# TensorE's step in an attention loop, reordered: latent products behind the transposes, mask opening the score group

## What was changed

In a step of TensorE the latent products of tile n-2 move from the end of the step to the place right behind the transposes. The mask's product opens the accumulation of a score tile, over its last 128 columns, and the three score products follow; before, it closed it. The last score product now signals that the scores are there. Amounts of work, buffers and waits stay as they are.

```diff
                 dst = sBank[n % 2]
+                pe.matmul(dst[:, w - P:w], identb[:, :], mask[:, :], start=True, stop=False, skip_group_check=True)
                 for m, (a, k) in enumerate(((qh, kTh), (qh, kTl), (ql, kTh))):
-                    pe.matmul(dst[:, 0:w], a[u % 4][:, qt * P:(qt + 1) * P], k[:, b * S:b * S + w],
-                              start=(m == 0), stop=False)
-                pe.matmul(dst[:, w - P:w], identb[:, :], mask[:, :], start=False, stop=True).then_inc(s_S, 1)
+                    mm = pe.matmul(dst[:, 0:w], a[u % 4][:, qt * P:(qt + 1) * P], k[:, b * S:b * S + w],
+                                   start=False, stop=(m == 2), skip_group_check=True)
+                mm.then_inc(s_S, 1)
...
             def step(it, k, s):
                 n = SPI * k + s
                 transposes(it, n)
+                if n >= 2:
+                    times_latents(it, n - 2)
                 if n + 2 < NN:
                     scores(it, n + 2)
                 for kind, i in fillers(k, s):
                     fill[kind](it, i)
-                if n >= 2:
-                    times_latents(it, n - 2)
```

## What the kernel has to compute

```python
x = L0_attn_x                                   # (2, 512, 512)
xn = _layernorm(x, axis=-1)
# attention, 32 heads
q = _rms_norm(x @ wq_a.T, q_norm_w) @ wq_b.T
...
scores = (jnp.einsum('bshd,bthd->bhst', q_nope, k_nope) + jnp.einsum('bshd,btd->bhst', q_pe, k_pe)) * scale
causal = jnp.tril(jnp.ones((s, s), bool))
scores = jnp.where(causal[None, None], scores, jnp.finfo(scores.dtype).min)
probs = jax.nn.softmax(scores, axis=-1)
out = jnp.einsum('bhst,bthd->bshd', probs, v).reshape(b, s, NH * V_DIM)
s = out @ wo.T
# gate
g = _silu(_L0_ffn_ref(xn, ...))                 # base product, and LoRA products of the two best experts
x = x + s * g
```

## Baseline

| | |
|---|---|
| time, median of 3 runs | 595.66 us (595.35 to 595.66) |
| span of the profiled execution | 593.6 us |
| time of the profiled execution | no other record of it than its span |
| PE busy | 561.3 us, 95%, 4880 matmuls |
| PEld busy | 442.1 us, 74% |
| DVE busy | 398.3 us, 67% |
| ACT busy | 381.8 us, 64% |
| POOL busy | 370.1 us, 62% |
| chain that ended last | PE 85%, DVE 10%, issue 2%, ACT 2%, DMA 1% |

### Its profile

How to read it: one execution, slowest core, us unless ns; L and a number is a source line. 1 busy time by engine, 2 the same in 40 slices (tenths; PEclk the granted TensorE clock), 3 DMA queues, 4 the chain that set the end, 5 groups by cost and what they waited for, 6 DMA issues and landing times.

```text
span 593.6 us, 14460 instructions
## 1 busy us (share of the span) xinstructions
PE 561.3 (95%) x4880; PEld 442.1 (74%) x4880; DVE 398.3 (67%) x899; ACT 381.8 (64%) x1050; POOL 370.1 (62%) x317
## 2 busy tenths in 40 slices
PE   4888999999999999999999999999999999999854
PEld 4766777777777878787777877787878777877643
DVE  5987674487566766676567666766676657766777
ACT  3534564478567866787578757876687658856650
POOL 0546475367647774777657765785668657874365
PEclk9998999999999999999999999999999999999997
DMA  8530020032102310131013100320023001200043
GB/s 287 157 112 1 9 50 10 10 89 62 47 20 58 90 49 11 46 106 49 9 49 97 49 18 20 111 64 18 9 90 78 27 18 57 59 19 19 1 144 141
DMA packets 16156, 35.00 MB, mean 59 GB/s; under 512 B 3648, under 2 KB 4160, under 8 KB 16000
## 3 DMA queue, kind: packets, MB, share of 16 engines
q1 hardware_dynamic: 15696, 33.64, 19.5%
q10 hardware_dynamic: 432, 1.00, 0.4%
HBM read 24.53 MB, written 2.10 MB: 45 GB/s over the span
## 4 chain that ended last, share of the span: by engine, by line
PE 85%; DVE 10%; issue 2%; ACT 2%; DMA 1%; SPq 0%; ACTq 0%; DVEq 0%
PE bank L482 20%; PE bank L431 15%; PE bank L403 13%; PE bank L491 13%; PE bank L504 9%; PE bank L447 3%; PE bank L484 3%; PE bank L412 3%; PE bank L388 2%; PE bank L420 2%; PE bank L352 1%; PE bank L468 1%; DVE nmax L1031 1%; DMA xin<-in_x 1%; DVE xn L877 1%
## 5 line engine op out<-in xcount | busy, mean ns | idle before, releaser
L1031 DVE TENSOR_REDUCE nmax<-bank 128x1 f32<-128x128 f32 (+3 forms) x256 | 124.8, 488 | 145.1 <-PE bank L484 144.4
L653 ACT ACTIVATE probs<-bank,nmax 128x128 f32<-128x128 f32 (+3 forms) x256 | 135.4, 529 | 102.8 <-DVE nmax L1031 102.5
L790 POOL TENSOR_TENSOR ql<-q,qh 128x512 fp32r<-128x512 f32 x64 | 82.4, 1288 | 154.3 <-ACT qh L646 154.2
L662 ACT ACTIVATE probsTh<-bank 128x128 f16<-128x128 f32 (+3 forms) x256 | 110.6, 432 | 44.9 <-PE bank L491 44.7
L1038 DVE SCALAR_TENSOR_TENSOR probsTl<-bank,probsTh 128x128 f16<-128x128 f32 (+3 forms) x256 | 123.8, 484 | 9.4 <-ACT probsTh L662 8.3
L491 PE MATMUL bank<-ident,probs 128*128 128x128 f32 x640 | 120.4, 286 | 4.2 <-DVE probsTl L1038 2.2
L482 PE MATMUL bank<-kTh,qh 128*128 128x128 f32 (+3 forms) x256 | 100.9, 394 | 0.0
L504 PEld LDWEIGHTS bank<-ch,probsTh 128*128 128x128 f16 x640 | 59.7, 99 | 46.9 <-issue 33.4
L764 POOL TENSOR_TENSOR q<-q,CQ 64x512 f32<-64x512 f32 x61 | 78.1, 1281 | 9.9 <-DMA qs<-q 2.7
L504 PE MATMUL bank<-ch,probsTh 128*128 128x64 f16 x640 | 84.3, 195 | 0.0
L504 PE MATMUL bank<-ch,probsTl 128*128 128x64 f16 x640 | 83.0, 193 | 0.0
(11 more groups left out here) (136 smaller groups left out, 1142.7 us busy)
## 6 DMA issues: line engine op xcount, KB each, us to landing
Wbuf<-in_wp SPq DMA_DIRECT2D x16, 576.0 KB, 3.9
qs<-q SPq DMA_DIRECT2D x122, 64.0 KB, 2.0
Wbuf<-in_wp SPq DMA_DIRECT2D x16, 448.0 KB, 3.5
xin<-in_x SPq DMA_DIRECT2D x8, 256.0 KB, 4.9
Wbuf<-in_x SPq DMA_DIRECT2D x1, 2048.0 KB, 9.8
out<-acc SPq DMA_DIRECT2D x8, 256.0 KB, 2.0
Wbuf<-in_wb SPq DMA_DIRECT2D x1, 1024.0 KB, 8.4
Wbuf<-in_w ACTq DMA_DIRECT2D x2, 456.0 KB, 5.4
```

The costliest lines, as they stand in the source:

```text
L653: act.activation(Pr[n % 4][:, 0:w], sBank[n % 2][:, 0:w], ACT.Exp, bias=nmax[:, n % 8:n % 8 + 1], scale=1.0, accum_out=sums[:, (u // 2) % ...
L662: act.activation(Ph[n % 4][:, 0:w], tBank[n % 2][:, 0:w], ACT.Copy, scale=PS).then_inc(s_ph, 1)
L790: pool.tensor_tensor(ql[u % 4][:, :], q32[u % 2][:, :], qh[u % 4][:, :].bitcast(f32), ALU.subtract)\
L1031: dve.tensor_reduce(nmax[:, n % 8:n % 8 + 1], sBank[n % 2][:, 0:w], AX.X, ALU.max, negate=True)\
```

## Forecast, written ahead of the run

TensorE, busy all the time, was taken to bound the loop. 192 x 0.10 + 64 x 0.04 = 22 us saved, against 4 us of waits, net about 18 us: 577.5 us, range 568 to 589 us.

## Measured

The edit hardly moved the run time (+0.24%).

| | before | after |
|---|---|---|
| time, median of 20 runs | 595.32 us (593.3 to 595.79) | 596.51 us (594.41 to 598.78) |
| ratio to before, 95% interval | | 1.0024 (1.0015 to 1.0034) |
| span of the profiled execution | 593.6 us | 594.5 us |
| its PE busy | 561.3 us | 557.6 us |
| its PEld busy | 442.1 us | 466.5 us |

The order brought nothing: the kernel is 0.24% slower. The granted clock is the same (1.00 in the loop in both traces). A round is measured from the start of one first transposition to that of 32 steps later; steps are numbered 0 to 31 in it.

A forecast was written before the change was run, and what follows sets the result against it.

The forecast's parts named there:

- the 22 us that were forecast: Saving on PE's path: 192 steps with a filler at 0.10 us, 64 without at 0.04 us.
- three exposed loads of 0.05 us each: From last latent product to second score product: 0.14 us of 0.52 us left for weight loads that nothing hides.
- The first 0.05 us of saving: Transposes would follow a filler or score product, so their first weight load hides: 0.05 us saved a step.
- The second 0.05 us: Behind the transposes a fp16 load that costs nothing replaces the scores' load: 0.05 us saved a step.
- The term at the mask: Mask to filler goes, saving 0.06 us for one load; mask to scores comes, costing 0.06 us.
- the forecast's own sum: Saving per step from the loads at transposes, scores and filler: about 0.10 us with a filler, 0.04 us without.
- The waits: Where steps without filler follow each other, PE waits for the exponential some 0.5 us, in eight rounds 4 us.
- The forecast's premise that TensorE waits for nobody: In the loop TensorE is busy all the time, so only how tightly its instructions follow each other counts.
- 0.15 us of slack: Steps without filler: exponential and accumulator read end at 321.55 us, transposes begin at 321.70 us, so slack is small.
- The danger named in the forecast: Chain scores, maximum, exponential, transposes on PE's path every step, 0.1 us wait above the saving: about 605 us; slower 0.08.

## Review

### Why the forecast of a faster kernel was wrong

**The main cause.** The new order saves TensorE (PE) only some 5 us, a quarter of the 22 us that were forecast, and gives it back, and 1 us more, as waits for VectorE (DVE) and ScalarE (ACT). The change put the latent products ahead of the scores, so that the scores, and what DVE does behind them, come up to 0.35 us later. The forecast was 577.5 us; measured were 596.51 us against 595.32 us, ratio 1.0024 (1.0015 to 1.0034). In each round of 32 steps in the loop, comparing each phase of a step (transposes, latent products, mask, scores, filler) with the lowest values of its own kind:

| per round of 32 steps, us | before | after | latents moved alone | mask moved alone | before, row maximum over 128 columns only | after, the same |
|---|---|---|---|---|---|---|
| above the lowest of its kind (waits) | 0.89 | 1.58 | 1.27 | 0.65 | 0.48 | 0.47 |
| the rest (pace of PE) | 61.10 | 60.53 | 62.58 | 61.79 | 61.11 | 60.51 |

(Six rounds; the lowest is the 5% point. A wait that comes in every step of a kind counts as pace here, and what is called one kind is a choice: others put the saving in pace between 0.5 and 0.75 us a round.) The change took 0.57 us a round off PE's pace, 4.6 us in eight rounds, and added 0.69 us a round of waits, 5.5 us. With the row maximum cut to 128 columns in both kernels, the waits are equal, and the new order leads by 4.4 us (585.73 against 590.15 us), which needs no such split: the pace is really saved, and the waits are really what takes it back.

**The step that failed: three exposed loads of 0.05 us each, two of which would vanish.** The forecast took 0.52 us from the last latent product to the second score product, counted 0.06 us for each of two transposes from their 128 columns, and called the remaining 0.14 us exposed weight loads. But an fp32 transposition keeps PE for 0.109 us, whether another one or a 16-bit load stands behind it: after the change, 347 pairs of transposes between 80 and 540 us stand 0.109 us apart (median), and so does the fp16 product behind the last one, though products with such a load follow each other after 0.029 us. 0.52 us is then 0.03 + 0.22 + 0.23 and only some 0.04 us beyond them. The first 0.05 us of saving (the first transposition behind a wide product) was 0.04 us. The second 0.05 us (transposes before a fp16 load instead of before the scores) never existed: what reads as exposed load belongs to the transposition and stays with it. The trace of before could have told: steps with 1, 2, 3 and 4 transposes took 0.065, 0.170, 0.280 and 0.389 us for them, 0.109 us for each further one.

That 0.05 us is one weight load, hidden behind a product of 512 columns and exposed at the transposes, was the author's estimate, and no run shows it. What the traces show is a distance: a product of 512 columns with a 32-bit load has 0.23 us to the next start behind another such product, 0.32 us behind a 16-bit one and 0.286 us behind a 32-bit one of 128 columns, and in the kernel before a second transposition and the score product of 512 columns behind it have 0.346 us together where 0.109 + 0.231 = 0.340 us would do. In the trace after, a 16-bit load has a record of 0.098 us, that of a score product one of 0.19 us. Products with a 16-bit load behind each other stand 0.029 us apart (64 columns), 32-bit products of 64 columns 0.112 us.

**The term at the mask was right in size, but what it saves at the filler comes in a third of the steps only.** What costs is a 32-bit product behind a 16-bit piece. A product of 512 columns has 0.32 us to the next start there instead of 0.23 us, at the scores as at the filler; transposes have 0.143 us instead of 0.109 us, as the kernel with the mask moved alone shows (latents, transposes, mask). Counting such places tells the fastest order of a step from the rest, to some 0.04 us; it does not rank those that have two:

| order of a step | 32-bit behind 16-bit | step 12 (output filler) | step 9 (no filler) |
|---|---|---|---|
| before: T, S, M, F, L | T, and F if there is one | 2.473 us | 1.378 us |
| after: T, L, M, S, F | S | 2.397 us | 1.369 us |
| latents moved alone: T, L, S, M, F | S, and F or T | 2.494 us | 1.422 us |
| mask moved alone: T, M, S, F, L | S and T | 2.448 us | 1.429 us |

(In step 9 of the kernel before the first score product also has 0.32 us, behind a transposition; but that transposition has only 0.028 us, and the three together take 0.49 us where 2 x 0.109 + 0.231 = 0.45 us would do: 0.04 us lost.)

The forecast booked 0.06 us paid at the scores against 0.06 us saved at the filler. Measured in its way, from the mask's start to the start of the second product behind it, it is 0.35 us at the filler before and 0.35 us at the scores after, where 0.29 us would do: 0.06 us on both sides. But the two cancel only in a step whose filler begins with a wide product behind wide scores. And without the second 0.05 us of the transposes the forecast's own sum leaves a step with a filler 0.05 us, where steps with an output projection gained 0.03 to 0.08 us, and a step without one 0.05 - 0.06 = -0.01 us, where step 9 gained 0.01 us and not 0.04 us. In the query steps the filler follows a score product of only 128 columns, and its first product still has 0.286 us to the next start instead of 0.23 us: the gain is 0.02 us instead of 0.10 us. A gain of 0.03 to 0.08 us comes only in the steps whose filler is an output projection or absorbs weights, 10 of 32. The transposes behind the two fillers that merge weights even lose 0.06 us each (steps 25 and 28), with the short row maximum too, so it is hardly a wait; no run shows why.

Whether it is the type or the shortness of the piece ahead that costs is not told apart: every 16-bit product here has 64 or 128 columns, and the query's 0.286 us behind a 32-bit product of 128 columns speaks for shortness.

**The waits: forecast too small, and in one place only.** The forecast gave them 0.5 us a round, 4 us in all, in the steps without fillers that follow each other, and held slack elsewhere to be over 1 us. There are 0.69 us a round more than before, 5.5 us. About half a microsecond of them is where the forecast hadn't looked: in steps 14 and 22 of a round the query product waits until DVE has added the output projection of two fillers ago to the accumulator, which frees the bank. DVE's program has the row maximum of the new scores ahead of that addition (in the timeline above it starts at 346.43 us, takes 0.69 us, and the addition starts at 347.04 us), and DVE gets the scores 0.35 us later since 12 latent products stand before them. (The forecast had 0.03 to 0.4 us; three to twelve products at 0.029 us are 0.09 to 0.35 us.) These two steps take 2.37 and 2.43 us instead of 2.11 and 2.18 us, step 31 (no filler, before two more such steps) takes 1.38 instead of 1.08 us. With the latents moved alone they are as long (2.36, 2.43, 1.32 us), with the mask moved alone 2.13, 2.19 and 1.13 us, and with the maximum over 128 columns in the reordered kernel 2.02, 2.04 and 1.09 us. So the move of the latent products ahead of the scores is the cause, through DVE's link.

The forecast's premise that TensorE waits for nobody was wrong too, and hid this: the kernel before already waited, in steps 14 and 22 (a query step without waits takes 2.04 us, and these two 2.03 us each once the row maximum is short) and before the transposes where the forecast read 0.15 us of slack, some 0.2 us a round. With the short row maximum alone, at the same work for PE, the kernel before took 590.15 us. The steps without fillers cost less than forecast, partly because of that: 0.30 us more in step 31, 0.09 us less in the three steps behind it, 0.2 us a round net and not 0.5 us.

**What was right.** PE bounds most of the loop (85% of the chain that ended last before, 76% after), its granted clock stays at 1.00 there in both kernels, and joining the 16-bit pieces is what saves: moving the latents alone cost 2.55%, moving the mask alone 0.55%, and both together 0.24%. The danger named in the forecast (the chain of scores, maximum, exponential and transposes coming onto PE's path) was the right one, above all in three steps of 32 and not in all.

Why transposes need 0.109 us stays open in part, since no run changed their type or size. 32-bit products of 64 columns (absorbed weights) stand 0.112 us apart as well, so the figure alone would fit a 32-bit load. But the first of these takes only 0.055 us where it follows a score product, while a single transposition behind a product of 512 columns and before a 16-bit one still takes 0.108 us (18 cases after). That speaks for the transposition itself and not for its load.

### What to carry to other kernels

Take the slot of a short instruction from the distance of starts in a run of its own kind before you call the time around it an exposed load; columns times the pace of long products gave half of it here, 0.058 us of 0.109 us. Count the places where a 32-bit product follows a short 16-bit one, for every kind of step: here step 12 took 2.397 us with one such place and 2.448 to 2.494 us with two, and each move alone, which leaves two, made the kernel slower by 2.55% or 0.55%. And when PE is rearranged so that the products that others wait for come later, read for every engine behind it which bank it would free late, in the starts of its products, compared with another step of the same work: PE's busy share, 95% before and 94% after, hides gaps like the 0.25 to 0.30 us of steps 14, 22 and 31, and the weight loads' waits mix them with rows of 0.26 us where nothing was lost. Such gaps in the kernel before also tell that there is no slack: a moment between a release and the instruction behind it is slack only if the engine was busy in it.

### What the hardware showed beyond that

An fp32 transposition of 128 x 128 took 0.109 us start to start, nearly twice the 0.058 us that its columns need at the pace of a 512-column product (0.231 us), and this did not change with a 16-bit load behind it or a 512-column product ahead of it. Ahead of a 32-bit score product of 512 columns the second transposition had 0.028 us and that product 0.318 us, together 0.346 us where 0.109 + 0.231 = 0.340 us would do; so next to nothing of that load showed. A transposition behind a 16-bit product took 0.143 us. A 512-column product behind a 16-bit one took 0.32 us instead of 0.23 us, whether the 16-bit one had 64 or 128 columns. A 32-bit product of 64 columns behind another took 0.112 us, one of 128 columns 0.112 us, one of 256 columns 0.12 us.
